# Whole float32 q and k, attention in batches of four steps, and one product for w2's sums

### Which function is being tuned?

```python
def _attention(q, k, v):
    logits = jnp.einsum('bqhd,bkhd->bhqk', q, k) / jnp.sqrt(jnp.float32(q.shape[-1]))
    logits = jnp.where(mask, logits, neg)            # causal
    probs = jax.nn.softmax(logits, axis=-1)
    return jnp.einsum('bhqk,bkhd->bqhd', probs, v)
# x: (8, 256, 128), w_qkv: (128, 16, 192), w_out: (16, 64, 128)
x = x + einsum('bshd,hde->bse', _attention(q, k, v), w_out)      # q, k, v from layernorm(x)
# w1: (512, 128), w2: (128, 512)
h = layer_norm(layernorm(x), ln1_g, ln1_b)
h = gelu(h @ ternary_quant(w1).T + b1)
h = layer_norm(h, ln2_g, ln2_b)
x = x + h @ ternary_quant(w2).T + b2
```

### What was edited?

q and k leave PSUM once, as float32 (`qk`), and all scores take them whole, one product for a head. The splits and joins are gone. Steps are taken in batches of up to four, with new PSUM banks and a new order on every engine. GpSimd normalises all 16 steps; the last one's normalisation on VectorE is gone. All ways of copying a step's transposed probabilities become one copy of 512 columns (for one step of 256 keys or two of 128). v's first copy moves from ScalarE to VectorE, and the copies of the attention's output take four steps at once. For w2, GpSimd scales the ternary weights by gain and by bias and adds the four chunks in two operations, and TensorE sums over the partitions in one product in place of sixteen instructions.

```diff
-        qk_hi = sb("qk_hi", [P, PAIRS, 2, S], F32R)
-        qk_lo = sb("qk_lo", [P, PAIRS, 2, S], F32R)
-        qk_whole = sb("qk_whole", [P, PAIRS, 2, P])
+        qk = sb("qk", [P, PAIRS, 2, S])
...
             def scores(s):
-                if s < PAIRS:
-                    rows = slice(tile_of(s) * P, (tile_of(s) + 1) * P)
-                    terms = [(a[:, p, 0, rows], c[:, p, 1]) for a, c in ((qk_hi, qk_hi), (qk_hi, qk_lo), (qk_lo, qk_hi))]
-                else:
-                    pe.wait_ge(qk_joined, p + 1)
-                    terms = [(qk_whole[:, p, 0], qk_whole[:, p, 1])]
...
+                if 4 <= s < PAIRS:
+                    pe.wait_ge(scores_masked, 2 * (s - s % 2 - 2))
+                elif s >= PAIRS:
+                    pe.wait_ge(scores_masked, PAIRS + (4 if s < PAIRS + 4 else 8))
+                rows = slice(tile_of(s) * P, (tile_of(s) + 1) * P)
+                for h in range(2):
+                    d = slice(h * D, (h + 1) * D)
+                    last = nc.tensor.matmul(ps_score[s][h], qk[d, p, 0, rows], qk[d, p, 1, 0:k], start=True, stop=True)
                 last.then_inc(scores_made, 1)
...
-                dve.wait_ge(scores_made, s + 1 if s < 2 else s + 2 - s % 2)
+                dve.wait_ge(scores_made, s + 2 - s % 2 if s < PAIRS else s + 4 - s % 4)
...
-            def qk_low(p):
...
+            def qk_copy(p):
+
+                dve.wait_ge(qk_made, 2 * p + 2)
+                nc.vector.tensor_copy(qk[:, p].rearrange("p c s -> p (c s)"), ps_qk(p)).then_inc(qk_ready[p], 2)
...
-            def join_qk(p):
...
+            def w2_scale(n):
 
                 pool.wait_ge(tern_ready[1], 1)
                 pool.wait_ge(gain_ready, 1)
+                nc.gpsimd.tensor_tensor(w2_scaled[:, n], tern[:, 1].rearrange("p (c e) -> p c e", c=HC),
+                                        gc2[:, n].unsqueeze(2).to_broadcast([P, HC, E]), ALU.mult).then_inc(w2_gained, 1)
+
+            def w2_halve():
+
+                pool.wait_ge(w2_gained, 2)
+                nc.gpsimd.tensor_tensor(w2_halves[:], w2_scaled[:, :, 0:HC // 2], w2_scaled[:, :, HC // 2:],
+                                        ALU.add).then_inc(w2_halved, 1)
+
+            def w2_add():
+
+                pool.wait_ge(w2_halved, 1)
+                nc.gpsimd.tensor_tensor(w2_total[:], w2_halves[:, :, 0], w2_halves[:, :, 1], ALU.add).then_inc(w2_added, 1)
...
-            def w2_sums(n, half):
...
+            def w2_sums():
+                pe.wait_ge(w2_added, 1)
+                pe.wait_ge(scores_masked, 2 * STEPS)
+                nc.tensor.matmul(ps_w2, ones[:], w2_total[:].rearrange("p n e -> p (n e)"),
+                                 start=True, stop=True).then_inc(w2_summed, 1)
```

More of the change, by code:

```diff
@@ L49, in keys @@
         return P * (tile_of(s) + 1)
-    def key_tiles(steps):
-        return sum(keys(s) for s in range(steps)) // P
     x_tiles = x.rearrange("(q p) e -> p q e", p=P)
@@ L134, in score_bank, with copy_of @@
             if s < PAIRS:
-                return bank[h][:, s % 2 * S:][:, 0:S]
-            return bank[h if s // 2 % 2 else (4, 6)[h]][:, s % 2 * P:][:, 0:P]
+                return bank[s % 4 // 2 * 2 + h][:, s % 2 * S:][:, 0:S]
+            return bank[(s - PAIRS) // 4 * 2 + h][:, s % 4 * P:][:, 0:P]
         ps_score = [[score_bank(s, h) for h in range(2)] for s in range(STEPS)]
-        def in_pair(s):
-            return PAIRS <= s < STEPS - 2
-        ps_T = [bank[2 + s % 2] if s < PAIRS else bank[{STEPS - 2: 6, STEPS - 1: 4}.get(s, 2)] for s in range(STEPS)]
+        def copy_of(s):
+            return s if s < PAIRS else PAIRS + (s - PAIRS) // 2
+        COPIES = PAIRS + PAIRS // 2
+        ps_T = [bank[7 if c % 2 else 5] for c in range(COPIES)]
         ps_q = [(bank[6] if p % 2 else bank[4])[:, 0:S] for p in range(PAIRS)]
@@ L148, in build_block @@
         ps_xT = [bank[5][:, 0:P], bank[3][:, 0:P]]
[L149 to L160, removed]
+        ps_v = [bank[n] for n in (4, 6, 4, 6)]
+        ps_out = [bank[4][:, s % 4 * P:][:, 0:P] for s in range(STEPS)]
+        ps_x1 = [bank[6][:, 0:P], bank[0][:, 0:P]]
+        ps_hT = [bank[6][:, P:2 * P], bank[7][:, 0:P]]
+        ps_up = [[bank[1][:, c * P:(c + 1) * P] for c in range(HC)],
+                 [bank[n][:, P:2 * P] for n in (4, 5, 7, 1)]]
+        ps_gram = [bank[2][:, 0:P + 2], bank[4][:, 2 * P:3 * P + 2]]
+        ps_down = [bank[3][:, 0:E], bank[5][:, 2 * P:2 * P + E]]
+        ps_abs = bank[6][:, 2 * P:2 * P + 2]
+        ps_w2 = bank[3][:, 2 * P:]
         x_loaded = sem("x_loaded")
@@ L182, in build_block @@
         qk_made = sem("qk_made")
-        qk_half = sem("qk_half")
-        qk_ready = sem("qk_ready")
-        qk_joined = sem("qk_joined")
+        qk_ready = [sem(f"qk_ready{p}") for p in range(PAIRS)]
         v_made = sem("v_made")
-        v_ready = [sem(f"v_ready{half}") for half in range(2)]
+        v_ready = [sem(f"v_ready{j}") for j in range(2 * QT)]
         scores_made = sem("scores_made")
@@ L192, in build_block @@
         probs_ready = sem("probs_ready")
-        end_inv_ready = sem("end_inv_ready")
-        end_probs_ready = sem("end_probs_ready")
         probsT_made = sem("probsT_made")
-        probsT_ready = sem("probsT_ready")
+        probsT_ready = [sem(f"probsT_ready{c}") for c in range(COPIES)]
         out_made = sem("out_made")
@@ L207, in build_block @@
         w2_gained = sem("w2_gained")
+        w2_halved = sem("w2_halved")
+        w2_added = sem("w2_added")
         w2_summed = sem("w2_summed")
@@ L344, in _ @@
             normalise(14)
+            normalise(15)
+            w2_scale(0)
             ln2_power(0)
-            w2_gains()
+            w2_scale(1)
+            w2_halve()
+            w2_add()
             ln2_power(1)
@@ L363, in v_high, with q_first @@
                 nc.scalar.copy(w_hi[:, a:z, 2], w_sb[:, a:z, 2]).then_inc(v_w_hi, 1)
[L365 to L370, removed]
-                else:
-                    act.wait_ge(qk_made, 2 * p + 2)
-                    nc.scalar.copy(qk_hi[:, p].rearrange("p c s -> p (c s)"), ps_qk(p)).then_inc(qk_half, 1)
+            def q_first():
+                act.wait_ge(qk_made, 1)
+                nc.scalar.copy(qk[:, 0, 0], ps_q[0]).then_inc(qk_ready[0], 1)
+            def qk_copy(p):
+                act.wait_ge(qk_made, 2 * p + 2)
+                nc.scalar.copy(qk[:, p].rearrange("p c s -> p (c s)"), ps_qk(p)).then_inc(qk_ready[p], 2)
             def v_copy(j):
@@ L386, in exponential, with probsT_copy @@
                                      accum_out=total[:, s, h:h + 1]).then_inc(exp_done, 1)
[L388 to L397, removed]
+            def probsT_copy(c):
+                if c < PAIRS:
+                    act.wait_ge(probsT_made, c + 1)
+                    nc.scalar.copy(probsT[:, c], ps_T[c][:]).then_inc(probsT_ready[c], 1)
+                else:
+                    s = 2 * c - PAIRS
+                    act.wait_ge(probsT_made, s + 2)
+                    both = ps_T[c][:].rearrange("p (s c) -> p s c", s=2)
+                    nc.scalar.copy(probsT[:, s:s + 2, 0:2 * P], both).then_inc(probsT_ready[c], 1)
             def weight_sum(n):
@@ L402, in weight_sum, with gelu @@
                 nc.scalar.activation(absolute[:, n], wf_sb[:, n], ACT.Abs, accum_out=abs_sum[:, n:n + 1]).then_inc(abs_done, 1)
[L404 to L409, removed]
+            def gelu(f, c):
+                act.wait_ge(up_made, HC if f == 0 else HC + c + 1)
+                nc.scalar.activation(gT[:, f, c, 0:P], ps_up[f][c], ACT.Gelu,
+                                     bias=b1[:, c:c + 1]).then_inc(gelu_done, 1)
             w_high(0, 0)
@@ L465, in _ @@
             exponential(12, 1)
-            probsT_copy(9)
+            probsT_copy(7)
             exponential(13, 0)
             exponential(13, 1)
-            probsT_copy(11)
             exponential(14, 0)
+            probsT_copy(8)
             exponential(14, 1)
             exponential(15, 0)
+            probsT_copy(9)
             exponential(15, 1)
[L474 to L478, removed]
+            probsT_copy(10)
+            probsT_copy(11)
+            gelu(0, 0)
+            gelu(0, 1)
+            gelu(0, 2)
+            gelu(0, 3)
+            gelu(1, 0)
+            gelu(1, 1)
+            gelu(1, 2)
+            gelu(1, 3)
         @block.vector
@@ L515, in xT_low, with k_first, qk_copy @@
                                         ALU.subtract).then_inc(xT_ready, 1)
-            def qk_low(p):
[L519 to L528, removed]
+            def k_first():
+                dve.wait_ge(qk_made, 2)
+                nc.vector.tensor_copy(qk[:, 0, 1], ps_k[0]).then_inc(qk_ready[0], 1)
+            def qk_copy(p):
+                dve.wait_ge(qk_made, 2 * p + 2)
+                nc.vector.tensor_copy(qk[:, p].rearrange("p c s -> p (c s)"), ps_qk(p)).then_inc(qk_ready[p], 2)
             def mask_and_max(s):
@@ L544, in invert @@
```

(227 more changed lines are left out.)

133 lines of the change are left out of this document (44 added, 89 removed).

### What did one profiled run look like?

How to read it: one execution, slowest core, us unless ns; L and a number is a source line. 1 busy time by engine, 2 the same in 40 slices (tenths; PEclk the granted TensorE clock), 3 DMA queues, 4 the chain that set the end, 5 groups by cost and what they waited for, 6 DMA issues and landing times.

```text
span 52.0 us, 1279 instructions; the slowest of 8 cores (51.1 to 52.0 us)
## 1 busy us (share of the span) xinstructions
PE 46.6 (90%) x414; PEld 40.7 (78%) x414; DVE 35.2 (68%) x156; ACT 35.7 (69%) x119; POOL 28.9 (56%) x46
## 2 busy tenths in 40 slices
PE   0899996699989999999999999999999999999700
PEld 0899985587868876997988987897798799999500
DVE  0063575499879769959996799993896614874730
ACT  3500705959999999999999989998972953044000
POOL 4605420460999997998994969568250704030400
PEclk9999999999999999999999999999999999999999
DMA  0486799997100000000000000000000000000101
GB/s 0 114 211 97 179 328 295 324 295 266 62 0 0 0 6 13 6 0 0 0 0 13 0 0 0 0 0 0 0 0 13 0 0 0 0 0 0 50 0 50
DMA packets 1573, 3.02 MB, mean 58 GB/s; under 512 B 160, under 2 KB 1056, under 8 KB 1568
## 3 DMA queue, kind: packets, MB, share of 16 engines
q1 hardware_dynamic: 1568, 2.96, 20.2%
HBM read 2.83 MB, written 0.13 MB: 57 GB/s over the span
## 4 chain that ended last, share of the span: by engine, by line
PE 69%; DMA 13%; ACT 4%; POOL 3%; SPq 3%; DVE 2%; issue 1%; DVEq 0%
DMA w_sb<-w_qkv 13%; PE bank L834 13%; PE bank L822 11%; PE bank L806 10%; PE bank L855 8%; PE bank L776 4%; PE bank L882 4%; PE bank L899 3%; PE bank L888 3%; PE bank L867 3%; POOL w_lo L276 3%; ACT w_hi L357 3%; PE bank L778 2%; PE bank L777 2%; SPq L244 2%
## 5 line engine op out<-in xcount | busy, mean ns | idle before, releaser
L291 POOL TENSOR_TENSOR probs<-probs,inv_total 128x512 f32<-128x512 f32 (+1 forms) x15 | 13.5, 912 | 3.7 <-DVE inv_total L544 3.5
L385 ACT ACTIVATE probs<-probs,neg_max 128x256 f32<-128x256 f32 (+1 forms) x32 | 14.3, 457 | 0.0
L537 DVE CUSTOM_DVE_ANT_0 probs<-bank,mask 128x256 f32<-128x256 f32 (+1 forms) x32 | 9.7, 352 | 1.0 <-PE bank L806 0.8
L822 PE MATMUL bank<-ident,probs 128*128 128x128 f32 x48 | 7.6, 278 | 0.0
L834 PE MATMUL bank<-probsT,v_sb 128*64 128x128 f32 x96 | 7.2, 281 | 0.0
L397 ACT COPY probsT<-bank 128x256 f32<-128x256 f32 x18 | 5.7, 379 | 1.5 <-PE bank L822 1.5
L905 PE MATMUL bank<-ident 128*128 128x128 f32 x24 | 5.2, 403 | 1.4 <-POOL ident L258 1.4
L276 POOL TENSOR_TENSOR w_lo<-w_sb,w_hi 128x128 fp32r<-128x128 f32 (+2 forms) x4 | 3.2, 812 | 5.9 <-ACT w_hi L357 5.8
L385 ACT ACTIVATION_READ_ACCUMULATOR probs<-probs,neg_max 128x1 f32 x32 | 6.4, 199 | 0.0
L834 PEld LDWEIGHTS bank<-probsT,v_sb 128*64 128x64 f32 x96 | 5.1, 136 | 1.3 <-issue 0.7
L822 PEld LDWEIGHTS bank<-ident,probs 128*128 128x128 f32 x48 | 5.5, 143 | 0.8 <-issue 0.5
(11 more groups left out here) (102 smaller groups left out, 99.1 us busy)
## 6 DMA issues: line engine op xcount, KB each, us to landing
w_sb<-w_qkv SPq DMA_DIRECT2D x1, 768.0 KB, 8.7
wo_sb<-w_out SPq DMA_DIRECT2D x1, 512.0 KB, 9.8
wf_sb<-w_ffn SPq DMA_DIRECT2D x1, 512.0 KB, 10.7
w_sb<-w_qkv SPq DMA_DIRECT2D x2, 192.0 KB, 4.0
w_sb<-w_qkv SPq DMA_DIRECT2D x1, 384.0 KB, 6.7
x_sb<-x SPq DMA_DIRECT2D x1, 128.0 KB, 2.2
out<-y SPq DMA_DIRECT2D x2, 64.0 KB, 1.6
col_sb<-columns SPq DMA_DIRECT2D x1, 71.0 KB, 10.1
```

Source lines behind the costliest of these rows:

```text
L291: nc.gpsimd.tensor_tensor(p_, p_, inv_total[:, s].unsqueeze(2).to_broadcast([P, 2, keys(s)]), ALU.mult).then_inc(probs_ready, 1)
L385: nc.scalar.activation(p_, p_, ACT.Exp, bias=neg_max[:, s, h:h + 1], scale=-1.0, accum_out=total[:, s, h:h + 1]).then_inc(exp_done, 1)
L537: nc.vector.tensor_tensor_reduce(out=probs[:, s, h, 0:k], in0=ps_score[s][h], in1=mask[:, 2 * P - k:], scale=1.0, scalar=MASKED, op0=ALU.a ...
L822: last = nc.tensor.transpose(ps_T[s][:, o:o + P], probs[:, s, h, kt * P:(kt + 1) * P], ident[:])
```

### What were the times without the change?

| | |
|---|---|
| time, median of 3 runs | 54.07 us (53.68 to 54.95) |
| span of the profiled execution, slowest core | 52.0 us (all cores 51.1 to 52.0) |
| granted TensorE clock, mean by core | 0.992 to 1.000 |
| busy: TensorE, weight loads | 46.6 us (90%), 40.7 us (78%) |
| busy: VectorE, ScalarE, GpSimd | 35.2 (68%), 35.7 (69%), 28.9 us (56%) |
| chain that ended last | TensorE 69%, DMA 13%, ScalarE 4%, GpSimd 3%, VectorE 2% |

### Faster or slower?

The edit saved 4.4% of the run time.

The changed kernel takes 51.64 us (median of 4, 51.43 to 52.84) where the kernel before takes 53.98 us (53.68 to 54.95). The ratio is 0.956, 95% interval 0.951 to 0.961: 2.3 us faster. The profiled execution took 51.56 us with a span of 49.5 us on its slowest core (all cores 48.7 to 49.5), where the span before was 52.0. Ratios, and the numbers of the last experiment, leave out slow executions, those over 1.5% above the fastest of their kernel: among them six of ten with five cuts and three of four of the changed kernel beside them, in which two or four cores of one die ran at a clock of about 0.85.

A forecast was written before the change was run, and what follows sets the result against it. TensorE was taken to bound the middle, 16 to 38 us. Terms -1.6 + 0.7 - 1.3 + 0.5 - 1.0 gave -2.7 us, with 0.4 us allowed for new waits: 51.8 us, range 50.4 to 53.8.

The forecast's parts named there:

- The step on these changes: TensorE's issue order: 27 changes of array shape become 16, at about 0.15 us each, saving about 1.6 us.
- The step on whole scores: TensorE's score products: eight steps of 256 whole keys, up to 0.54 us each against 0.45 split, add 0.7 us.
- The step on w2: Sums over w2 on TensorE: one product for sixteen instructions saves 1.3 us; 0.5 given back before the Gram products.
- the fourth: TensorE between 8 and 16 us: its 1.0 us idle goes, through one q/k copy and the fifth pair's projection moved.
- 0.4 us allowed for new waits of the batches: Allowance of 0.4 us, set against the summed saving of 2.7 us, for new waits that the batches bring.
- The way to a slower kernel: TensorE behind late masks, probabilities, bank copies, and w2 operations: 3.5 us of waits give about 55.0 us; over 2% slower 0.10.
- ScalarE's relief: ScalarE loses seven casts of 0.585 us each; worth nothing by itself, it only lets the products follow each other.

The follow-up runs named there:

- the last experiment: Changed kernel with five blocks of score or value products cut in two, and the unchanged changed kernel beside it: 53.74 to 54.22 us against 51.56 us.
- five cuts: Changed kernel with five blocks of score or value products cut by full-size product groups, 10 more shape changes: 53.74 to 54.22 us, ratio 0.999 to the kernel before.

### Why was the prediction right, and which step of it was not?

The prediction said 51.8 us, and 51.64 was measured; one of its steps failed, and errors of other terms made up for it. The main cause of the gain, shown by experiment: TensorE, which bounds both kernels, changes its array shape 16 times in place of 27 (score products use 64 rows of the array, value products 64 columns, everything else the whole of it). With the same instructions in the changed kernel and only 10 changes put back into TensorE's order, the time went from 51.6 to 53.8 us, with 12 to 54.4. Less what those orders lost in waits, a change cost 0.18 to 0.19 us.

The step on these changes (0.15 us for one, 1.6 us for 11) had the mechanism, and its sum is about what was gained, by two errors that cancel. The price was a fifth short: it was read from one kind of exit, transposes behind scores at 0.59 against 0.44 us. The entries cost too (0.19 us into scores, 0.14 to 0.16 into value products), and the exit to a projection costs 0.20. But only 9 of the 11 changes lie behind v's second projection, in the stretch where the kernel became shorter; at 0.18 to 0.19 us they come to 1.6 to 1.7 us. The stream of products gives the same. From there to the last product it went from 34.97 to 32.43 us, 2.54 us less. Of these, 0.97 belong to the sums over w2 and 0.35 to a wait for the last weights that went; whole scores cost 0.38 more. That leaves 1.6 us for the nine changes, an estimate from these differences. The Trainium skill, page TensorEngine Tiling (Array Packing), section Key Properties, states that changing the tiling mode drains TensorE. The pieces here agree that a change costs time in either direction, 0.14 to 0.20 us.

The step on whole scores (eight steps of 256 keys, 0.7 us dearer) had the right sign and was somewhat too large: with whole q and k alone in the kernel before, a pair of steps went from 0.90 to 1.06 us, and six steps together cost 0.38 us more. The time of that kernel did not move (ratio 0.999, 0.994 to 1.003).

The step on w2 (1.3 us saved, 0.5 given back, so 0.8) held in its net. With the sixteen instructions put back the time rose 0.6 us and the stream 0.97. The product takes 0.53 us where 0.45 was forecast, and the Gram products behind it, which wait for the GELU, take 0.72 in place of 0.45, so 0.3 was given back and not 0.5.

The step that failed is the fourth: that the 1.0 us which TensorE idled between 8 and 16 us would go, because q and k are ready after one copy. On the slowest core it idled 1.24 us there in the changed kernel, and over all eight cores 0.55 us on average, where it was 0.58. Two waits did shrink or go: the one of the scores for q and k, 0.42 to 0.23 us, and the one for GpSimd's low part of the last weights, as the projection that needs it now comes over 1 us later. Two others stood against them. The slowest core waits until 10.0 us for weights whose load ends at 8.97 us before and 8.94 after, and the change does nothing for that. And the new PSUM plan puts v's first projection into the bank of the third pair's q and k, so it waits 0.5 us for their copy, which VectorE takes only after both masks of step 0 (0.4 to 0.5 us on three of the eight cores, and on five of eight in another execution). It started at 12.39 us, where it had started at 12.43. So of the 1.0 us the kernel got 0.35, which lie behind v's projections. The rest was made up by 0.4 us allowed for new waits of the batches, which did not come, by whole scores that cost 0.4 in that stretch and not 0.7, and by up to 0.2 more from w2. That these came within 0.2 us of the forecast is luck in part.

The way to a slower kernel that the prediction named (TensorE standing behind late masks, probabilities and copies) did not happen: after 16 us the changed kernel shows no such wait of TensorE. But it was near. With 4.2 us of ScalarE work added, TensorE waited 1.0 us for ScalarE to copy a transposed tile out of its bank, its busy time between 14 and 36 us fell from 22.00 to 20.62 us, and the kernel took 53.8 us. The prediction said that ScalarE's relief is worth nothing by itself; the run with whole q and k alone shows that. That the larger batches lose all of their gain when ScalarE has this load was not said.

What is not settled: how the changed kernel's gain divides between fewer shape changes and w2 to better than 0.4 us, as the time and the stream differ by that for w2. Nor was a kernel run with the new order but split q and k; the extra ScalarE copies stand in for it, with their load but without its VectorE and GpSimd parts, so they make it likely, and do not show, that the relief is a condition of the gain. And why 0.38 us of dearer score products did not show in the time of the kernel with whole q and k alone is open.

### What carries over to other kernels?

Where TensorE bounds a kernel that mixes products of different array shapes, count the changes of shape in its order: grouping the same instructions was worth more here (about 1.6 us, nearly 0.2 for each change) than removing instructions (1.0 us at most, for w2). Larger groups need the other engines' results for the whole group earlier, so look first for an engine with little to spare (here ScalarE, 21.6 of 22 us busy) and relieve it in the same change: the relief alone gave nothing, and the larger groups with 4.2 us of extra ScalarE work gave nothing. A saving in waits that is read from an idle sum needs the releaser of each wait, and the same sum on the other cores: part of it can be the load of the weights, and a new plan of banks can put a new wait where an old one went.

### What did the hardware show that was not expected?

A change of array shape shows in both directions, as a longer first piece of the next group, and full-size products pay it as well: 0.43 against 0.23 us for a projection of 512 columns, 0.42 against 0.22 for two instructions of an output projection, 0.59 against 0.44 for four transposes.
